# Cross-attention on eight cores: where row scores begin, rows of one round, and when high parts are sent

## The chip, the cores and the metric

The kernel runs on the 8 cores of one Trainium2 chip, as one program on eight sets of data; no core waits for another. A core has TensorE (PE, with its weight loads as PEld), VectorE (DVE), ScalarE (ACT), GpSimd (POOL) and SyncE (SP, which here only issues DMAs). The time is the device time in microseconds of the slowest core, and lower is better.

## The reference, cut to what matters

```
q = hidden_state @ Wq + bq            # 32 heads of 32
k = encoder_hidden_state @ Wk + bk    # 8 key groups of 32, 4 query heads to each
v = encoder_hidden_state @ Wv + bv
scores = einsum(q, k) / sqrt(32) + mask
attn = softmax(scores, axis=-1)
out = einsum(attn, v) @ Wo + bo + hidden_state
return layernorm(out) * gamma + beta   # over the last axis
```

All is float32, with 4 batches of 1024 query rows, 1024 keys and a model width of 1024. The mask handed in is all zero; the kernel finds that out while it runs, and takes the branch without a mask.

## The kernel before, in words

**Tiling.** Each core takes half of one batch: 512 query rows (four tiles `t` of 128) against all 1024 keys (eight tiles `s` of 128). A product of float32 quality is made of high and low parts: ScalarE rounds a tile to its high part, VectorE subtracts to get the low part, and TensorE adds up high x high, high x low and low x high. For the scores the three products are stacked along the contraction: `q_stack` holds the rows (high, high, low) of a query tile, `k_stack` the rows (high, low, high) of the keys, 96 rows in all. Two more rows of `q_stack` hold the high and the low part of the negated row maximum, against ones in `k_stack`, so that the second score comes out with the maximum subtracted.

**Stages.** First the key projection, with the query projection `m` = 0 inside it (lines 382 to 399), then query projection 1 and the value projection (lines 433 to 456), then part of query projection 2 (457 to 459), then eight rounds `x`, one per key group, of eight steps `s` (523 to 557), then the output projection (575 to 591) and the layer norm.

**Rows.** Before a round can begin, the row maxima of its key group must be known. They come from a first score, row by row: a row (x, r) is one query tile and one head, r = 0 to 15. `score_q` (line 401) makes it, with two matmuls into one of two PSUM buffers `sc_q`, taken in turn; `maximum` on VectorE (line 818) adds the mask and reduces it. So row r waits until row r - 2 has been reduced (line 416). Row 0 of a group also waits for its queries, for the high and low parts of its keys, and so on (lines 404 to 413); row 1 waits for the negated maxima of the group before (line 415), as these pass through the same PSUM buffer: `turn_max` transposes the maxima on TensorE (line 422), `read_max` on ScalarE writes their high part (line 662), `low_max` on VectorE the low part (line 837). The 16 rows of group 0 and 7 of group 1 are spread over the value projection and query projection 2, by `V_ROWS` (line 55: per key tile `t`, three counts after 8, 16 and 24 matmuls) and `Q2_ROWS`. After that each round makes 16 rows for the groups to come, by `ROWS_AT` (line 51: per round, a count for each of the eight steps), seven rows ahead (`LEAD`).

**A step of a round.** TensorE makes four scores of a key tile against 512 query rows (`score_k`, line 461), ScalarE takes their exponentials (line 684), TensorE multiplies those of the step before with the values (`times_v`, line 475), then come the rows of this step and, in steps 6, 7, 0 and 1, a quarter of a later query projection (six matmuls, `begin_ahead`, line 513, after the first row of the step); from round 5 on, steps 6 and 7 have no projection left. Step 5 also holds `turn_max` (line 541) and, on VectorE, the scaling of the last round's output (lines 843 to 865).

**Sums of the exponentials.** GpSimd adds the key tiles of a round up in a chain, in halves (`add`, lines 753 to 770), ten half adds, then two more of the last key tiles after VectorE has added a pair of tiles (`add_pair`, line 869, in step 0 of the next round). From round 5 on the chain is shorter (`ADDS`, line 61).

**SyncE's order of sends** is written by hand (lines 316 to 360). `stack_q(m)` (line 296) copies a projected query tile into `q_stack`, with twelve DMAs: eight of the high part, four of the low part, from `q_out_hi` (ScalarE, line 613) and `q_out_lo` (VectorE, line 787). `store_max(x)` (line 306) copies the two parts of the negated maxima. In round x SyncE does `stack_q(x + 2)`, one load of `wq`, and `store_max(x + 1)`. A DMA issue holds the queue for some 0.6 us.

Of the kernel before, what the change touches and what calls it, by code (L numbers as in the profile page):

```python
# [29 lines left out]
CT = H // P  # L30
TT = CH // P
ST = L // P
# [15 lines left out]
Q_AT = (6, 7, 0, 1)  # L48
Q_OUT_AT, WQ_HI_AT, WQ_LO_AT = 1, 7, 2

ROWS_AT = [(1, 3, 2, 2, 1, 2, 2, 3)] * 5 + [(1, 3, 2, 2, 1, 3, 2, 2), (1, 2, 2, 2, 2, 0, 0, 0), (0,) * 8]
LEAD = 7
Q_FIRST = 3

V_ROWS = ((0, 0, 0), (0, 0, 0), (1, 1, 1), (1, 1, 1), (1, 1, 1), (1, 1, 1), (1, 1, 1), (1, 1, 1))
Q2_ROWS = (3, 2)
EARLY_ROWS = 12
K_FIRST = 4
# [11 lines left out]
def wait(engine, semaphore, value):  # L70

    if value > 0:
        engine.wait_ge(semaphore, value)
# [8 lines left out]
def f32(ap):  # L82
    return ap.bitcast(F32)
# [7 lines left out]
def ahead(x, s):  # L91

    at = [LEAD + sum(ROWS_AT[x][:s]) + r for r in range(ROWS_AT[x][s])]
    return [(x + 1 + a // ROWS, a % ROWS) for a in at if x + 1 + a // ROWS < NX]


def first_rows(kind, n, part):

    places = [("q", 2, p, c) for p, c in enumerate(Q2_ROWS)]
    for t in reversed(range(ST)):  # L100
        places = [("v", t, p, c) for p, c in enumerate(V_ROWS[t])] + places
    at = 0
# [6 lines left out]
def cross_attention(nc, xT, x_rows, ctxT, mask, maskT, wq, wk, wv, bq, bk, bv, wo, bo, gamma, beta, identity, out):  # L109
# [3 lines left out]
    with ExitStack() as st:  # L113
# [92 lines left out]
        q_out1, q_out2, k_out1, k_out2, v_added = sem("q_out1"), sem("q_out2"), sem("k_out1"), sem("k_out2"), sem("v_added")  # L206
# [6 lines left out]
        max_turned, max_high, max_ready = sem("max_turned"), sem("max_high"), sem("max_ready")  # L213
# [34 lines left out]
        def max_rows(x):  # L248

            return slice(0, ROWS) if x % 2 == 0 else slice(MAX_WIDE - ROWS, MAX_WIDE)  # L250
# [7 lines left out]
        def _(sp):  # L258
# [36 lines left out]

            def stack_q(m):

                sp.wait_ge(q_out2, m + 1)
                if m == 0:
                    sp.wait_ge(k_projected, 4)  # L300
                wait(sp, k_scored, EXPS * (m - 2))
                for row, part in enumerate((q_out_hi, q_out_hi, q_out_lo)):
                    for h in range(HEADS):
                        sp.dma_start(f32(q_stack[m % 3][row * D:(row + 1) * D, h]), f32(part[h * D:(h + 1) * D])).then_inc(q_loaded[m % 3], 16)  # L304

            def store_max(x):

                sp.wait_ge(max_ready, x + 1)
                for part in range(2):
                    sp.dma_start(f32(q_stack[x % 3][R3 + part:R3 + part + 1]).rearrange("o h (t l) -> o (h t) l", l=P),  # L310
                                 f32(neg_max_t[max_rows(x), part])).then_inc(nm_loaded[x % 3], 16)

# [6 lines left out]
            sp.wait_ge(kv_lo_done, 3 * CT)  # L319
            sp.dma_start(bv_r[:], bv.partition_broadcast(P)).then_inc(bv_in, 16)  # L320
            stack_q(0)
            sp.wait_ge(x_lo_done, X_PIECES)
            sp.wait_ge(k_out2, 2)
# [6 lines left out]
            stack_k_lo(1)  # L330
            load_mask(3)
            stack_q(1)
            for i in range(2, 4):
                stack_k_hi(i)
            for i in range(2, 5):
                stack_k_lo(i)
            load_wq(3)
            store_max(0)
            for x in range(NX):
                if x + 2 < NX:  # L340
# [22 lines left out]
        def _(pe):  # L363
# [18 lines left out]
            for k in range(CT):  # L382
# [11 lines left out]
                for i in range(4):  # L394
                    m, f = divmod(i, 2)
# [26 lines left out]
            def turn_max(x):  # L422

                pe.wait_ge(q_maxed, ROWS * (x + 1))
                start = x % 2 * ROWS
                nc.tensor.transpose(sc_q[1][0:MAX_WIDE, 0:P], row_max[:, start:start + MAX_WIDE], ident[:]).then_inc(max_turned, 1)

            def score_rows(*place):
                for x, r in first_rows(*place):
                    score_q(x, r)  # L430
# [5 lines left out]
            for t in range(ST):  # L436
                if t in (2, 3):
                    pe.wait_ge(q_out2, t - 1)
                wait(pe, v_added, t - 3)
                keys = slice(t * P, (t + 1) * P)  # L440
                terms = [(k, a, w) for k in range(CT) for a, w in ((ctx_hi, wv_hi), (ctx_hi, wv_lo), (ctx_lo, wv_hi))]
                for n, (k, a, w) in enumerate(terms):
                    last = nc.tensor.matmul(v_bank(t), a[:, k, keys], w[:, k], start=n == 0, stop=n == len(terms) - 1)  # L443
                    if n == len(terms) - 1:
                        last.then_inc(v_projected, 1)
                    if n % CT == CT - 1:
                        score_rows("v", t, n // CT)
                    if t == ST - 1 and n == CT - 1:
                        pe.wait_ge(v_added, 6)
                        pe.wait_ge(ones_set, 1)  # L450
                        pe.wait_ge(mask_summed, NC * TT)
                        nc.tensor.matmul(out_ps[0:D, 0:TT * NC], ones[:], mask_abs[:], start=True, stop=True).then_inc(mask_met, 1)
                    if t == ST - 1 and n == 2 * CT - 1:
                        pe.wait_ge(consts_set, 2)
                        pe.wait_ge(consts_in, 48)
                        turn_max(0)
# [603 lines left out]
```

## Time and profile before

| what | us |
|---|---|
| median of 3 runs (lowest to highest) | 382.26 (381.64 to 382.26) |
| the profiled execution, device time | 382.0 |
| its span, first to last instruction, slowest core (core 2) | 380.2 |
| spans of cores 0 to 7 | 379.6, 378.1, 380.2, 379.0, 378.7, 379.7, 379.3, 378.4 |
| busy: PE, DVE, POOL, ACT (of 380.2) | 357.5, 296.4, 224.2, 204.8 |

The profile is of one execution; a page shows its slowest core. Times in rows count from that core's first instruction. An engine's busy time includes matmuls that overlap, as their ends are modelled. In a row of the order of time, the bracket at its end gives the idle time of that engine just before, and what ended it.

### The profile page before, as it was taken

What the parts mean: (1) busy time and instruction counts of PE and PEld (TensorE: products, weight loads), DVE (VectorE), ACT (ScalarE), POOL (GpSimd) and SP (SyncE); (2) the same over time, 40 slices, a digit from 0 to 9 for tenths busy, and PEclk for the clock granted to TensorE, in tenths of its full rate; (3) what the DMA queues carried; (4) which work ended last, traced back from release to release, by engine and by line L of the source; (5) the groups of instructions that cost most, each with busy time, mean ns of one, the idle gap of its engine ahead of it and who ended that gap; (6) DMA issues with size and microseconds to landing.
All of it is one profiled execution on the core that took longest, in us unless ns stands there. A gap on an engine that the chain in (4) does not pass through costs nothing.

```text
span 380.2 us, 5142 instructions; the slowest of 8 cores (378.1 to 380.2 us)
## 1 busy us (share of the span) xinstructions
PE 357.5 (94%) x1826; PEld 219.0 (58%) x1826; DVE 296.4 (78%) x432; ACT 204.8 (54%) x364; POOL 224.2 (59%) x93
## 2 busy tenths in 40 slices
PE   1999999979989999999999999999899999999992
PEld 1878899855456546546544653664344333478881
DVE  2496569985958997997999799797796549994974
ACT  3575583315756666666666666466575787530000
POOL 0000510000997999799799799979949949950000
PEclk9999999999999999999999999999899999999997
DMA  6999886300320130040022002003495330000121
GB/s 185 271 297 279 225 233 144 105 3 2 73 69 0 44 98 3 7 131 3 1 71 71 2 22 64 0 2 83 124 278 209 91 134 2 0 0 2 55 110 55
DMA packets 15740, 33.72 MB, mean 89 GB/s; under 512 B 3296, under 2 KB 4832, under 8 KB 15456
## 3 DMA queue, kind: packets, MB, share of 16 engines
q1 hardware_dynamic: 15712, 33.38, 30.9%
q8 instruction: 14, 0.23, 0.3%
q14 instruction: 14, 0.11, 0.1%
HBM read 22.75 MB, written 2.10 MB: 65 GB/s over the span
## 4 chain that ended last, share of the span: by engine, by line
PE 70%; DVE 13%; SPq 6%; issue 5%; DMA 4%; ACT 1%; DVEq 0%
PE sc_q L418 14%; PE sc_k L472 13%; PE out_misc L483 12%; PE out_misc L377 9%; DVE junk L833 4%; SPq L304 4%; PE out_misc L443 3%; PE sc_k L377 3%; PE sc_q L563 3%; PE out_misc L563 3%; PE sc_k L563 3%; PE sc_k L443 3%; DMA x_raw<-xT 3%; PE sc_q L392 2%; DVE wo_hi L883 1%
## 5 line engine op out<-in xcount | busy, mean ns | idle before, releaser
L757 POOL TENSOR_TENSOR probs<-probs 128x1024 f32<-128x1024 f32 x84 | 204.8, 2458 | 72.0 <-PE out_misc L483 55.8
L833 DVE CUSTOM_DVE_ANT_0 junk<-sc_q,mask_q 128x1024 bf16<-128x1024 f32 x122 | 145.4, 1219 | 35.5 <-PE sc_q L418 32.6
L684 ACT ACTIVATE probs<-sc_k 128x512 f32<-128x512 f32 x236 | 128.4, 597 | 81.7 <-PE sc_k L472 81.2
L472 PE MATMUL sc_k<-q_stack,k_stack 98*128 98x512 f32 x236 | 84.7, 435 | 1.0 <-ACT probs L684 1.0
L418 PE MATMUL sc_q<-k_stack,q_stack 96*128 96x512 f32 x256 | 77.3, 403 | 6.0 <-DVE row_max L833 2.8
L472 PEld LDWEIGHTS sc_k<-q_stack,k_stack 98*128 98x128 f32 x236 | 40.1, 190 | 62.4 <-ACT probs L684 53.7
L483 PE MATMUL out_misc<-probs,v_sb 128*32 128x512 f32 x512 | 69.1, 612 | 0.1
L418 PEld LDWEIGHTS sc_q<-k_stack,q_stack 96*128 96x128 f32 x256 | 45.4, 189 | 21.1 <-DVE row_max L833 6.6
L750 POOL MEMSET k_stack<- 2x8192 f32 x1 | 6.9, 6940 | 41.8 <-DVE wv_lo L811 41.8
L874 DVE TENSOR_TENSOR probs<-probs 128x1024 f32<-128x1024 f32 x14 | 24.8, 1804 | 5.0 <-PE out_misc L483 5.0
L483 PEld LDWEIGHTS out_misc<-probs,v_sb 128*32 128x32 f32 x512 | 10.2, 108 | 20.5 <-issue 19.8
L392 PE MATMUL sc_q<-ctx_hi,wk_hi 128*128 128x512 f32 x32 | 13.6, 426 | 7.6 <-ACT ctx_hi L629 7.6
L377 PE MATMUL out_misc<-x_hi,wq_hi 128*128 128x512 f32 x48 | 18.9, 394 | 0.0
L377 PE MATMUL out_misc<-x_hi,wq_lo 128*128 128x512 f32 x48 | 18.9, 394 | 0.0
L783 DVE TENSOR_TENSOR wq_lo<-wq_raw,wq_hi 128x1024 fp32r<-128x1024 f32 x8 | 16.3, 2038 | 3.2 <-ACT wq_hi L605 3.2
L377 PE MATMUL out_misc<-x_lo,wq_hi 128*128 128x512 f32 x48 | 18.8, 391 | 0.0
L744 ACT ACTIVATE std<-mv,eps 128x1 f32<-128x1 f32 x4 | 1.2, 296 | 31.3 <-DVE mv L984 31.3
L805 DVE TENSOR_TENSOR ctx_lo<-ctx_raw,ctx_hi 128x512 fp32r<-128x512 f32 x16 | 10.9, 692 | 7.7 <-ACT ctx_hi L629 7.6
L629 ACT ACTIVATE ctx_hi<-ctx_raw 128x512 fp32r<-128x512 f32 x16 | 10.1, 633 | 8.4 <-DMA ctx_raw<-ctxT 7.9
L563 PE MATMUL sc_q<-over_probs,k_stack 128*128 128x512 f32 x60 | 14.1, 392 | 0.3 <-DVE over_probs L890 0.3
L392 PE MATMUL sc_q<-ctx_hi,wk_lo 128*128 128x512 f32 x32 | 13.4, 419 | 0.0
L563 PEld LDWEIGHTS sc_q<-over_probs,k_stack 128*128 128x128 f32 x60 | 11.2, 188 | 3.1 <-DVE over_probs L890 0.8
(110 smaller groups left out, 474.0 us busy)
## 6 DMA issues: line engine op xcount, KB each, us to landing
ctx_raw<-ctxT SPq DMA_DIRECT2D x16, 256.0 KB, 9.2
wq_raw<-wq SPq DMA_DIRECT2D x8, 512.0 KB, 4.0
q_stack<-q_out_hi SPq DMA_DIRECT2D x64, 64.0 KB, 2.0
wo_raw<-wo SPq DMA_DIRECT2D x8, 512.0 KB, 12.1
x_raw<-xT SPq DMA_DIRECT2D x4, 512.0 KB, 10.8
mask_q<-mask SPq DMA_DIRECT2D x4, 512.0 KB, 12.7
q_stack<-q_out_lo SPq DMA_DIRECT2D x32, 64.0 KB, 2.0
x_res<-x_rows SPq DMA_DIRECT2D x1, 2048.0 KB, 10.9
```

Source lines behind the costliest of these rows:

```text
L377: last = nc.tensor.matmul(q_bank(m), (wq_hi, wq_lo)[w][wq_slot(m)][:, k], a[:, k], start=n == 0, stop=n == len(terms) - 1)
L392: nc.tensor.matmul(bank[2 * m + f], w[:, k, m * P:(m + 1) * P], ctx_hi[:, k, keys], start=k == 0 and n == 0, stop=False)
L418: last = nc.tensor.matmul(sc_q[r % 2][:, f * CH:(f + 1) * CH], q_stack[x % 3][0:R3, h, t * P:(t + 1) * P], k_stack[0:R3, x, f * CH:(f + 1) ...
L443: last = nc.tensor.matmul(v_bank(t), a[:, k, keys], w[:, k], start=n == 0, stop=n == len(terms) - 1)
L472: nc.tensor.matmul(k_bank(x, s, h), k_stack[0:R, x, s * P:(s + 1) * P], q_stack[x % 3][0:R, h], start=True, stop=True).then_inc(k_scored, 1)
L483: last = nc.tensor.matmul(out_ps[h * D:(h + 1) * D], v_sb[:, s, x * D:(x + 1) * D], probs[:, s, h], start=s == 0, stop=s == ST - 1, tile_p ...
L563: last = nc.tensor.matmul(tiles[t][:, cols], o_split[:, g, a, rows], (wo_first, wo_second)[w][g][:, cols], start=g == 0 and i == 0, stop=g ...
L684: nc.scalar.activation(probs[:, s, h], k_bank(x, s, h), ACT.Exp).then_inc(exp_done, 1)
L757: nc.gpsimd.tensor_tensor(flat(to)[:, cols], flat(tile)[:, cols], flat(to)[:, cols], ALU.add).then_inc(key_added, 1)
L783: nc.vector.tensor_tensor(wq_lo[wq_slot(m)][:], wq_raw[:], f32(wq_hi[wq_slot(m)][:]), ALU.subtract).then_inc(wq_lo_done, 1)
L833: nc.vector.tensor_tensor_reduce(out=(early_junk if early and r % 2 else junk[r % 2])[:], in0=sc_q[r % 2][:], in1=mask_q[:, t], scale=1.0, ...
L874: nc.vector.tensor_tensor(flat(ST - 1)[:, cols], flat(ST - 2)[:, cols], flat(ST - 1)[:, cols], ALU.add).then_inc(pair_added, 1)
```

## The change

Four edits. The schedule of rows in the value projection (`V_ROWS`) begins one row sooner: group 0 starts at the end of key tile 1 instead of after the first eight matmuls of key tile 2, and the last tile has one row fewer, with none after its second eight matmuls; the number of rows is the same. `turn_max(0)` is issued one matmul sooner. Round 5 gets the row counts of rounds 0 to 4: two rows in step 5 and three in step 7, instead of three and two. `stack_q` waits for the high part alone and sends it, and waits for the low part ahead of the last four DMAs; `store_max` likewise sends the high part of the maxima once it is written.

```diff
--- before.py
+++ after.py
@@ -48,11 +48,11 @@
 Q_AT = (6, 7, 0, 1)
 Q_OUT_AT, WQ_HI_AT, WQ_LO_AT = 1, 7, 2
 
-ROWS_AT = [(1, 3, 2, 2, 1, 2, 2, 3)] * 5 + [(1, 3, 2, 2, 1, 3, 2, 2), (1, 2, 2, 2, 2, 0, 0, 0), (0,) * 8]
+ROWS_AT = [(1, 3, 2, 2, 1, 2, 2, 3)] * 6 + [(1, 2, 2, 2, 2, 0, 0, 0), (0,) * 8]
 LEAD = 7
 Q_FIRST = 3
 
-V_ROWS = ((0, 0, 0), (0, 0, 0), (1, 1, 1), (1, 1, 1), (1, 1, 1), (1, 1, 1), (1, 1, 1), (1, 1, 1))
+V_ROWS = ((0, 0, 0), (0, 0, 1), (1, 1, 1), (1, 1, 1), (1, 1, 1), (1, 1, 1), (1, 1, 1), (1, 0, 1))
 Q2_ROWS = (3, 2)
 EARLY_ROWS = 12
 K_FIRST = 4
@@ -295,18 +295,20 @@
 
             def stack_q(m):
 
-                sp.wait_ge(q_out2, m + 1)
+                sp.wait_ge(q_out1, m + 1)
                 if m == 0:
                     sp.wait_ge(k_projected, 4)
                 wait(sp, k_scored, EXPS * (m - 2))
                 for row, part in enumerate((q_out_hi, q_out_hi, q_out_lo)):
+                    if row == 2:
+                        sp.wait_ge(q_out2, m + 1)
                     for h in range(HEADS):
                         sp.dma_start(f32(q_stack[m % 3][row * D:(row + 1) * D, h]), f32(part[h * D:(h + 1) * D])).then_inc(q_loaded[m % 3], 16)
 
             def store_max(x):
 
-                sp.wait_ge(max_ready, x + 1)
-                for part in range(2):
+                for part, written in enumerate((max_high, max_ready)):
+                    sp.wait_ge(written, x + 1)
                     sp.dma_start(f32(q_stack[x % 3][R3 + part:R3 + part + 1]).rearrange("o h (t l) -> o (h t) l", l=P),
                                  f32(neg_max_t[max_rows(x), part])).then_inc(nm_loaded[x % 3], 16)
 
@@ -450,7 +452,7 @@
                         pe.wait_ge(ones_set, 1)
                         pe.wait_ge(mask_summed, NC * TT)
                         nc.tensor.matmul(out_ps[0:D, 0:TT * NC], ones[:], mask_abs[:], start=True, stop=True).then_inc(mask_met, 1)
-                    if t == ST - 1 and n == 2 * CT - 1:
+                    if t == ST - 1 and n == 2 * CT - 2:
                         pe.wait_ge(consts_set, 2)
                         pe.wait_ge(consts_in, 48)
                         turn_max(0)
```

## Rows read from the trace of the kernel before

**Rows 1.** Span and mean granted TensorE clock of three cores

```profile
core 1: 378.1 us, clock 0.994
...
core 2: 380.2 us, clock 0.988
...
core 5: 379.7 us, clock 0.990
```

**Rows 2.** Core 2, GpSimd in order of time: start, duration, instruction, [idle before]

```profile
94.57 25.07 POOL L757 TENSOR_TENSOR probs<-probs 128x1024 f32<-128x1024 f32 x10 [45.42 <-PE out_misc L483]
...
154.27 30.00 POOL L757 TENSOR_TENSOR probs<-probs 128x1024 f32<-128x1024 f32 x12 [2.30 <-DVE probs L874]
...
251.15 29.10 POOL L757 TENSOR_TENSOR probs<-probs 128x1024 f32<-128x1024 f32 x12 [2.30 <-DVE probs L874]
```

**Rows 3.** Core 3, GpSimd in order of time

```profile
93.59 25.09 POOL L757 TENSOR_TENSOR probs<-probs 128x1024 f32<-128x1024 f32 x10 [44.58 <-PE out_misc L483]
...
250.08 29.10 POOL L757 TENSOR_TENSOR probs<-probs 128x1024 f32<-128x1024 f32 x12 [2.30 <-DVE probs L874]
```

**Rows 4.** Core 2, instructions of line 874 (pair adds): shortest/median/longest ns

```profile
L874 DVE TENSOR_TENSOR probs<-probs x14: 1211/1224/2944, 118.5 to 306.4; 128x1024 f32<-128x1024 f32 x14
```

**Rows 5.** Core 3, TensorE in order of time, round 1

```profile
123.24 0.73 PE L418 MATMUL sc_q<-k_stack,q_stack 96*128 96x512 f32 x2 [0.39 <-DVE row_max L833]
```

**Rows 6.** Core 2, all engines in order of time, round 0

```profile
92.12 0.69 ACT L613 ACTIVATE q_out_hi<-out_misc,bq_c 128x512 fp32r<-128x512 f32 x1 [0.99 <-PE out_misc L377]
...
95.03 0.75 DVE L787 SCALAR_TENSOR_TENSOR q_out_lo<-out_misc,bq_c,q_out_hi 128x512 fp32r<-128x512 f32 x1
...
105.88 1.21 PE L418 MATMUL sc_q<-k_stack,q_stack 96*128 96x512 f32 x4 [1.21 <-DMA q_stack<-q_out_lo]
```

**Rows 7.** Core 2, DMA issues at 48.1 to 48.6: size, us from issue to landing

```profile
k_stack<-k_out_lo SPq DMA_DIRECT2D x1, 128.0 KB, 2.4
```

**Rows 8.** Core 5, SyncE and TensorE in order of time, value projection

```profile
47.16 0.57 SPq L294 DMA_DIRECT2D k_stack<-k_out_lo  x1
...
49.26 0.28 PE L443 MATMUL out_misc<-wv_hi,ctx_lo 128*128 128x256 f32 x1
...
50.34 0.63 PE L418 MATMUL sc_q<-k_stack,q_stack 96*128 96x512 f32 x2
```

**Rows 9.** Core 2, SyncE and TensorE in order of time, value projection

```profile
48.20 0.59 SPq L294 DMA_DIRECT2D k_stack<-k_out_lo  x1
...
50.64 0.70 PE L418 MATMUL sc_q<-k_stack,q_stack 96*128 96x512 f32 x2
```

**Rows 10.** Core 2, TensorE in order of time, end of the value projection

```profile
74.70 0.28 PE L426 MATMUL sc_q<-ident,row_max 128*80 128x128 f32 x1
...
76.42 0.73 PE L418 MATMUL sc_q<-k_stack,q_stack 96*128 96x512 f32 x2 [0.49 <-DVE neg_max_t L840]
```

**Rows 11.** Core 2, TensorE in order of time, round 5, step 5

```profile
267.10 0.73 PE L418 MATMUL sc_q<-k_stack,q_stack 96*128 96x512 f32 x2 [0.15 <-DVE neg_max_t L840]
268.83 1.04 PE L418 MATMUL sc_q<-k_stack,q_stack 96*128 96x512 f32 x2 [1.00 <-DVE row_max L833]
```

**Rows 12.** Core 2, all engines in order of time, query projection 2

```profile
78.39 1.10 PE L418 MATMUL sc_q<-k_stack,q_stack 96*128 96x512 f32 x4
...
80.49 0.73 PE L418 MATMUL sc_q<-k_stack,q_stack 96*128 96x512 f32 x2 [1.01 <-DVE row_max L833]
```

**Rows 13.** Core 1, TensorE in order of time, round 5, step 7

```profile
273.79 1.09 PE L418 MATMUL sc_q<-k_stack,q_stack 96*128 96x512 f32 x4
```

**Rows 14.** Core 2 twice, core 1: stretch, busy of PE PEld DVE ACT POOL, then clock

```profile
77.00:122.00 45.00, 41.40 (x199) 23.82 (x198) 32.96 (x51) 23.03 (x42) 24.56 (x11) 1.00 0.12 31
269.10:272.40 3.30, 3.30 (x12) 0.89 (x11) 2.56 (x5) 1.08 (x2) 3.16 (x2) 0.50 0.38 120
...
269.10:272.40 3.30, 3.30 (x21) 1.74 (x24) 2.63 (x5) 2.44 (x5) 3.16 (x3) 1.00 1.17 323
```

**Rows 15.** Core 1, GpSimd in order of time

```profile
250.32 30.13 POOL L757 TENSOR_TENSOR probs<-probs 128x1024 f32<-128x1024 f32 x12 [2.30 <-DVE probs L874]
```

## The prediction, before the changed kernel was run

> **What bounds the kernel now.** I read the page first. TensorE (PE) is the busiest engine by far, so I listed its pauses after the projections one by one, from the order of time. Next came the cores, because the metric is the slowest of eight: core 2 sets it with 380.2 us, core 5 follows with 379.7, and core 1 is the fastest with 378.1 and a better granted clock [rows 1]. The profiled execution took 382.0 us, so 1.8 us lie around the span. It is 0.26 us under the median of 382.26, and the three runs spread over 0.6 us; all sums below are made against 382.0.
>
> The third view is GpSimd (POOL) in order of time, and it decides most. In a middle round its twelve half adds run back to back for 30.0 us, then it idles 2.30 us for VectorE (DVE), and the next group begins: 32.3 us a round [rows 2]. From its first add to the group that begins in round 5 it is 156.58 us on core 2 and 156.49 on core 3 [rows 2, 3], though the two cores pause TensorE in quite different places. So GpSimd sets the pace of rounds 0 to 4, and a pause of TensorE inside them is filled from slack. The link is the pair add on VectorE (L874): alone it takes 1.21 us, but at the longest it takes 2.94, as the first of a pair stands until GpSimd's chain has ended, and the row maxima are queued behind it [rows 4]. On core 3, which waits little for its queries in round 0, TensorE waits 0.39 us in round 1 for a row maximum behind that pair [rows 5]. After the chain of round 5 GpSimd has one add fewer and waits for TensorE: from there to the end TensorE and VectorE are the path.
>
> Two stretches can therefore give or lose time: what lies ahead of GpSimd's first add, and what follows round 5's middle.
>
> **The change, part by part.** *High parts of queries sent when written.* In round 0 ScalarE has the high part at 92.81 (92.12 + 0.69); VectorE writes the low part, behind two row maxima, by 95.78; SyncE starts its twelve sends after that, and row 0 of key group 2 waits 1.21 us for them [rows 6]. Now eight sends start about 2.9 us sooner, and all twelve end about as much sooner. SyncE only waits in front of the last four instead; behind it stand one load of wq and two sends of maxima, and they move up. Read from TensorE alone, this is worth the 1.21 us. The equal distances of [rows 2, 3] say that it is worth 0: the 1.21 us come back as waits behind the pair add. I take 0, being what the whole stretch shows and not one pause, and keep -1.2 as the end of the range. The Trainium skill (SBUF — State Buffer, Who interferes with whom) speaks against this part as well: a VectorE operation with two SBUF inputs and a GpSimd one that reads SBUF exclude each other, and whichever starts first blocks the other to its end. By that rule the sum is 0 for this part, by TensorE's pause alone it is -1.21; the pair adds of [rows 4] agree with the rule. Where the stall goes: into round 1, steps 0 and 1, as on core 3.
>
> *High parts of maxima sent when written.* Two sends per round; the first one leaves one VectorE operation sooner. No pause of TensorE in this trace ends with a landing of maxima, so this is 0 either way. Its cover is the three steps of a round between the sends and the score that reads them; without these it would be worth that one operation, some 0.3 us a round.
>
> *Rows one sooner in the value projection.* The work is the same 18 rows and 192 matmuls, so only pauses count. Row (0,0) moves ahead of the first eight matmuls of key tile 2. On core 5 the low part of key group 0 is issued at 47.16 and takes about 2.4 us [rows 7, 8], landing at 49.5 to 49.6. The last matmul of tile 1 starts at 49.26, so TensorE reaches the row at 49.38 and waits some 0.2 us, where it waited for nothing [rows 8]. On core 2 that send leaves at 48.20 and lands at 50.6, and row (0,0) starts at 50.64, at that landing, already now [rows 7, 9]. Moved up by eight matmuls (0.96 us), it starts no sooner; TensorE stands 0.96 us longer. At the other end the 0.49 us pause in front of row (1,1), which waits for the negated maxima, goes: their turn (74.70) comes two blocks of matmuls after row (0,15) instead of one, and about nine matmuls stand between the turn and the row as before, but with the maxima of round 0 done sooner [rows 10]. The wq split of 1.2 us on VectorE shifts by one row, beside both. Sum: +0.96 - 0.49, less about 0.1 for the turn's own short wait, is +0.4 on core 2; +0.2 - 0.5 is -0.3 on core 5. Ends: -0.5 (no wait at the row) and +0.5. All of it reaches GpSimd's first add, and so the end.
>
> *Rows of round 5.* Step 5 has three rows in a row now, and the third, (7,2), waits 1.00 us until VectorE has done the first [rows 11]. With the change the third row goes to step 7, as in other rounds. But in rounds 0 to 4 six matmuls of a query projection stand between the first and second row of step 7, and round 5 has none left to project. Three rows back to back cost a pause wherever two buffers hold them: in the query stage before round 0 the third starts 2.10 us after the first and pauses 1.01 [rows 12]. On core 1 the last row of step 7 begins at about 274.3 (second of the two from 273.79) [rows 13]. After the change: without (7,2), step 6 starts some 1.7 us sooner; its second row waits for the maximum of (7,1), done at about 269.7; step 7's first row comes near 272.2 and its third 2.1 later, at 274.3. So the pause moves and the row is worth 0 (ends -1.0, all of it gained, and +0.1).
>
> The clock is the gain. On core 2 the granted clock is 0.50 (1.2 instead of 2.4 GHz) from 269.1 to 272.4, right after pauses of 0.15 and 1.00; on core 1 it stays at 1.00 [rows 11, 14]. From round 5's group on GpSimd to the end core 2 needs 380.2 - 251.15 = 129.05 us, core 1 needs 378.1 - 250.32 = 127.78 [rows 1, 2, 15]: the half clock costs 1.27 us. The moved pause stands alone, and alone the 1.01 and 1.21 us of [rows 6, 12] were followed by no fall: from 77 to 122 the clock is 1.00 [rows 14]. So I take -1.3 (ends -1.3 and 0).
>
> Sum on core 2: 382.0 + 0.4 + 0 + 0 - 1.3 = 381.1. If no core gets its keys as late as core 2, core 5 is the slowest: 379.7 - 0.3 - 1.3 + 1.8 = 379.9.
>
> **The rivals.** *The sends count.* If the pair add has room to move, round 0's 1.21 is gained too: 379.9. For it: TensorE's pause. Against: the equal distances. *The clock falls all the same.* The pause moved to (7,6) is as long as the one at (7,2), and something small beside it would do: 381.1 + 1.3 = 382.4, no change that can be told. For it: the fall came after just such a pause. Against: the two pauses above that it did not follow. The Trainium skill (TensorE: Matmul & The Clock Gate, What's actually happening) holds that the watch on activity runs freely and isn't set by the kernel's start, so which cores are hit is partly chance; core 1, spared after the same pause, agrees. *Slower: the clock falls at row (0,0).* On a core with late keys TensorE now stands 1.2 us there, more than the two pauses that came before the fall in round 5. The stretch at 0.50 was 3.3 us long [rows 14]; in the value projection, where TensorE has no slack, half of that is lost: 381.1 + 1.7 = 382.8, slower than 382.0 by 0.2%. It decides where the low keys land a full 1.2 us after tile 1's last matmul, as on core 2; on core 5 it is 0.2.
>
> **How the numbers follow.** A measurement of this kernel can tell about 0.2%, 0.76 us. Forecast (either slowest core) 0.62, the sends count 0.08, the clock falls all the same 0.22, slower at row (0,0) 0.08. Below 381.24 lie the first two but for a few hundredths: faster 0.66. Within 0.2% lie the second clock case and those hundredths, 0.25; slower 0.09. The range of 379.5 to 382.5 runs from the low cases at 379.9, with 0.4 for the ends of the value projection, to the clock case.
>
> **What would show it.** Right: no 0.50 clock near 269 to 276 on any core; a pause of about 1 us before (7,6) at step 7 in place of (7,2); sends of queries some 3 us sooner with no pause at (2,0), but one near (2,10) or (3,1); GpSimd's first add to round 5's group still 156.5; no pause at (1,1), and 0.2 to 1.2 us at (0,0). Wrong: GpSimd's distance falls by 0.5 or more (then the sends count); the clock at 0.50 in another place; or no pause at (7,6), so that round 5 is shorter by another 1.0.

## The result, and the profile of the changed kernel

The changed kernel took 379.69 us in the median of five runs (379.66 to 381.27), against 382.26 (381.64 to 382.32) for the kernel before beside it: a ratio of 0.995 [0.9931, 0.9969]. Two more comparisons gave 380.66 against 382.20, 0.9958 [0.9943, 0.9972], and 380.17 against 381.51, 0.9965 [0.9952, 0.9979]. So it is faster by 0.35 to 0.5 %, which is 1.3 to 1.9 us of 382. The medians themselves lie 2.6, 1.5 and 1.3 us apart: in the first comparison the median passes over the 381.27, and the means are 380.04 and 382.03. Here and below, runs in the chip's slower state, in which a whole die has a low clock, are left out. The forecast was 381.1, made against 382.0, so 0.9 us faster.

First the cores of the changed kernel. The profiled execution is the slowest of the first five (381.27 us). Lines of the kernel after have numbers higher by 2 than before.

```profile
core 1: 377.0 us, clock 0.995
core 2: 377.6 us, clock 0.996
...
core 5: 376.4 us, clock 0.994
core 6: 379.5 us, clock 0.997
```

No core has the low clock that cores 2 and 5 have in [rows 1]. Core 6 is the slowest because its value projection starts at 45.17 us, on the others at 41.8 to 43.5: that is loading, ahead of everything that the change touches. The mean of the eight spans is 377.4, where it was 379.1.

The clock, in the windows of core 2 (busy PE, PEld, DVE, ACT, POOL, then clock), for the stretches of [rows 14]:

```profile
77.00:122.00 45.00, 42.58 (x204) 24.64 (x203) 34.68 (x53) 24.24 (x45) 26.77 (x11) 1.00 0.11 31
268.50:271.90 3.40, 3.27 (x17) 1.49 (x16) 3.09 (x6) 2.14 (x4) 3.26 (x3) 1.00 0.85 251
271.90:275.30 3.40, 2.38 (x13) 1.38 (x16) 2.53 (x5) 1.25 (x3) 3.26 (x2) 1.00 1.01 270
```

It stays at 1.00 (2.4 GHz) in round 5, where it was 0.50 (1.2 GHz), and so on all eight cores; before, six of eight fell there for 3.41 us.

TensorE of core 2 in order of time, at the rows that the prediction spoke of:

```profile
49.41 0.70 PE L420 MATMUL sc_q<-k_stack,q_stack 96*128 96x512 f32 x2 [0.27 <-issue]
...
74.22 0.27 PE L428 MATMUL sc_q<-ident,row_max 128*80 128x128 f32 x1
...
75.40 0.63 PE L420 MATMUL sc_q<-k_stack,q_stack 96*128 96x512 f32 x2
...
103.43 1.10 PE L420 MATMUL sc_q<-k_stack,q_stack 96*128 96x512 f32 x4
...
123.00 0.73 PE L420 MATMUL sc_q<-k_stack,q_stack 96*128 96x512 f32 x2 [0.41 <-DVE row_max L835]
...
274.06 0.73 PE L420 MATMUL sc_q<-k_stack,q_stack 96*128 96x512 f32 x2 [1.02 <-DVE row_max L835]
```

In order: row (0,0) waits 0.27; the low part of its keys was sent at 46.95 and took 2.4 us. Row (1,1) at 75.40 waits for nothing, where it waited 0.49 [rows 10]. Row (2,0) at 103.43 waits for nothing, where it waited 1.21 [rows 6]. Instead (2,10) waits 0.41 behind the pair add, as core 3 did at a like place [rows 5]. The last row, (7,6), waits 1.02, as (7,2) did [rows 11].

GpSimd of core 2, in order of time, against [rows 2]:

```profile
93.49 26.08 POOL L759 TENSOR_TENSOR probs<-probs 128x1024 f32<-128x1024 f32 x10 [44.47 <-PE out_misc L485]
120.73 29.98 POOL L759 TENSOR_TENSOR probs<-probs 128x1024 f32<-128x1024 f32 x12 [1.16 <-DVE probs L876]
153.01 29.96 POOL L759 TENSOR_TENSOR probs<-probs 128x1024 f32<-128x1024 f32 x12 [2.30 <-DVE probs L876]
...
249.82 12.18 POOL L759 TENSOR_TENSOR probs<-probs 128x1024 f32<-128x1024 f32 x5 [2.30 <-DVE probs L876]
```

From its first add to round 5's group it now takes 249.82 - 93.49 = 156.33 us; it took 156.58. Core 2's 380.2 - 377.6 = 2.6 us thus split into 1.08 ahead of GpSimd's first add (94.57 to 93.49), 0.25 in rounds 0 to 4, and 1.27 from round 5's group to the end (129.05 to 127.78). Of the 1.08, 0.42 is loading: the value projection starts at 43.24, before at 43.66. The 1.27 is the difference that the prediction took between a core that falls and one that does not; what it consists of is shown below, at the pause that moved.

Why the sends give so little shows in the first of these rows. The pair adds of that stretch, line 876 of core 2 (shortest, median, longest ns):

```profile
L876 DVE TENSOR_TENSOR probs<-probs x10: 1209/2054/3399, 116.0 to 248.5; 128x1024 f32<-128x1024 f32 x10
```

VectorE reaches round 0's pair add (116.0) so early that its first half starts ahead of GpSimd's tenth half add. GpSimd's ten adds stretch from 25.07 [rows 2] to 26.08, its idle time shrinks from 2.30 to 1.16, and the next group starts at the same distance but for 0.13. The second half of the pair stands for 3.40 us. The Trainium skill (SBUF — State Buffer, Who interferes with whom) says that of two such operations the one issued first holds the shared port for its whole length and the other stands still; the trace agrees, with 1.01 us of stretch on one side and 3.40 against 1.21 on the other.

### The profile page after: what moved, and what is told of

Read it like the earlier page. It is cut to its first block, busy times and chain, and to the rows that moved or that the text cites. A ratio compares the mean times of both kernels' runs of the same rounds, so it can differ in the third digit from the quotient of the medians.

```text
span 379.5 us, 5142 instructions; the slowest of 8 cores (375.9 to 379.5 us)
## 1 busy us (share of the span) xinstructions
PE 355.5 (94%) x1826; PEld 217.9 (57%) x1826; DVE 298.3 (79%) x432; ACT 204.7 (54%) x364; POOL 226.2 (60%) x93
## 4 chain that ended last, share of the span: by engine, by line
PE 68%; DVE 18%; issue 7%; DMA 3%; SPq 3%; ACT 1%; DVEq 0%
PE sc_q L420 14%; PE sc_k L474 13%; PE out_misc L485 11%; PE out_misc L379 7%; DVE junk L835 7%; DMA x_raw<-xT 3%; PE sc_k L445 3%; PE out_misc L445 3%; PE sc_q L565 3%; PE out_misc L565 3%; PE sc_k L565 3%; PE sc_k L379 2%; PE sc_q L394 2%; DVE wo_hi L885 1%; DVE probs L876 1%
## 5 line engine op out<-in xcount | busy, mean ns | idle before, releaser
L485 PE MATMUL out_misc<-probs,v_sb 128*32 128x512 f32 x512 | 68.2, 604 | 0.1
L876 DVE TENSOR_TENSOR probs<-probs 128x1024 f32<-128x1024 f32 x14 | 26.7, 1942 | 5.0 <-PE out_misc L485 5.0
L746 ACT ACTIVATE std<-mv,eps 128x1 f32<-128x1 f32 x4 | 1.2, 295 | 31.2 <-DVE mv L986 31.2
```

Source lines behind the costliest of these rows:

```text
L485: last = nc.tensor.matmul(out_ps[h * D:(h + 1) * D], v_sb[:, s, x * D:(x + 1) * D], probs[:, s, h], start=s == 0, stop=s == ST - 1, tile_p ...
L876: nc.vector.tensor_tensor(flat(ST - 1)[:, cols], flat(ST - 2)[:, cols], flat(ST - 1)[:, cols], ALU.add).then_inc(pair_added, 1)
```

## The experiments

The theory going in was this: a core gains 1.3 where the clock held at 0.50 in round 5, 0.2 to 0.4 from the value projection, and next to nothing from the sends, as GpSimd sets the pace. Rivals: the sends count; the moved pause counts; the half clock comes back in another place. The mean of all core spans is given beside the median, since the slowest of eight cores depends on rare events. "Low" counts core spans with a mean clock of 0.990 or less; every profiled core so low had a 0.50 stretch inside the rounds or the value projection. The count is too small where a fall left the mean higher: three profiled cores that fell in the rounds had 0.992. By the scatter of single executions, the difference of two mean spans has a standard error of about 0.1 us.

| kernel | median us | ratio to before | mean core span (before) | low (before) |
|---|---|---|---|---|
| rows of round 5 alone | 381.44 | 0.9983 [0.9959, 1.0008] | 378.90 (379.24) | 4 of 96 (125 of 280) |
| value projection alone | 382.68 | 1.0002 [0.9981, 1.0024] | 378.99 (379.24) | 50 of 96 |
| sends alone | 381.75 | 0.9979 [0.9959, 0.9999] | 378.93 (379.24) | 38 of 88 |
| change, step 7's third row in step 4 | 381.93 | 0.998 [0.9959, 1.0001] | 379.31 (379.24) | 36 of 96 |
| the change again | 380.66 | 0.9958 [0.9943, 0.9972] | 378.24 (379.21) | 1 of 88 (73 of 184) |
| change with late sends | 381.40 | 0.998 [0.9962, 0.9997] | 378.61 (379.21) | 4 of 96 |
| change, half of GpSimd's columns | 377.44 | 0.9883 [0.9857, 0.991] | 375.10 (379.21) | 0 of 48 |
| the same with late sends | 379.80 | 0.9938 [0.9915, 0.9961] | 376.51 (379.21) | 2 of 56 |
| change, that row in round 6 | 380.62 | 0.9968 [0.9955, 0.998] | 378.14 (379.10) | 1 of 72 (59 of 136) |
| change, row (0,0) sooner still | 381.63 | 1.0 [0.9982, 1.0019] | 378.99 (379.10) | 3 of 96 |
| the change again | 380.17 | 0.9965 [0.9952, 0.9979] | 377.56 (378.66) | 1 of 40 (36 of 72) |
| change, keys sent by ScalarE | 380.00 | 0.9954 [0.9941, 0.9968] | 377.16 (378.66) | 0 of 40 |

**One part at a time.** Rows of round 5 alone:

```diff
-ROWS_AT = [(1, 3, 2, 2, 1, 2, 2, 3)] * 5 + [(1, 3, 2, 2, 1, 3, 2, 2), (1, 2, 2, 2, 2, 0, 0, 0), (0,) * 8]
+ROWS_AT = [(1, 3, 2, 2, 1, 2, 2, 3)] * 6 + [(1, 2, 2, 2, 2, 0, 0, 0), (0,) * 8]
```

> Only the rows of round 5 as in other rounds. Theory (the clock is the gain): the pause of 1.0 us goes from row (7,2) to row (7,6), no core has the clock at 0.50 inside round 5, and from GpSimd's first group of round 5 to the end it is 127.8 us on every core in place of 129.0 on most: 1.2 to 1.3 us faster than before. Rival (the pause itself is gained): no pause before (7,6) and 2.2 to 2.5 us faster. Rival (the clock fell for another reason, as the sends): 0.50 is still seen near 269 and the time is that of before.

No profiled core fell in the rounds; (7,6) waits 1.02 on all eight. In the timed runs the low spans go from 125 of 280 to 4 of 96: this edit, and neither of the other two below, removes the fall after round 5's step 5. The expected 1.2 to 1.3 us did not come: the median is 0.9 lower, with an interval that still holds 1, and the mean span 0.34. From round 5's group to the end it is 127.8 to 128.5 us on all cores, where cores that fell needed 129.0; but fewer than half of the spans before were low. Core 2, TensorE in round 5, against [rows 11]:

```profile
266.35 0.74 PE L418 MATMUL sc_q<-k_stack,q_stack 96*128 96x512 f32 x2 [0.15 <-DVE neg_max_t L840]
...
274.62 0.73 PE L418 MATMUL sc_q<-k_stack,q_stack 96*128 96x512 f32 x2 [1.02 <-DVE row_max L833]
```

The 0.15 in front of (7,1) is there as before, and the long pause comes 8 us later instead of 1.7.

The value projection alone:

```diff
-V_ROWS = ((0, 0, 0), (0, 0, 0), (1, 1, 1), ..., (1, 1, 1), (1, 1, 1))
+V_ROWS = ((0, 0, 0), (0, 0, 1), (1, 1, 1), ..., (1, 1, 1), (1, 0, 1))
-                    if t == ST - 1 and n == 2 * CT - 1:
+                    if t == ST - 1 and n == 2 * CT - 2:
```

> Only the value projection's rows and the earlier turn. Theory: from the first matmul of the value projection to GpSimd's first add 50.0 to 50.3 us in place of 50.5, on a core with late keys 50.6 to 50.9; the clock still falls after (7,2) on most cores; 0.2 to 0.5 us faster than before, which the timing can hardly tell from nothing. Rival (a pause of 1.2 us at row (0,0) also lets the clock fall): 0.50 near 50 on a core, and slower by 1 us or more.

From the first value matmul to GpSimd's first add it is 50.0 to 50.4 us, against 50.5 before (50.9 on core 2): 0.25 less in the mean span. The median does not follow, as the falls stay (50 of 96 spans). The two lines of this edit were not tried apart. One core showed something new. Core 6, TensorE in order of time, then its windows, then GpSimd:

```profile
105.42 1.21 PE L418 MATMUL sc_q<-k_stack,q_stack 96*128 96x512 f32 x4 [1.27 <-DMA q_stack<-q_out_lo]
```

```profile
105.00:106.50 1.50, 1.08 (x5) 0.89 (x6) 0.16 (x1) 0.09 (x1) 1.50 (x1) 1.00 0.66 109
106.60:110.00 3.40, 3.40 (x13) 0.99 (x12) 2.12 (x4) 1.09 (x2) 3.26 (x3) 0.50 0.27 98
110.00:114.00 4.00, 4.00 (x22) 2.32 (x20) 2.43 (x4) 2.17 (x4) 4.00 (x2) 1.00 0.00 0
```

```profile
94.04 25.03 POOL L757 TENSOR_TENSOR probs<-probs 128x1024 f32<-128x1024 f32 x10 [45.54 <-PE out_misc L483]
121.96 4.74 POOL L757 TENSOR_TENSOR probs<-probs 128x1024 f32<-128x1024 f32 x2 [2.89 <-DVE probs L874]
127.96 25.10 POOL L757 TENSOR_TENSOR probs<-probs 128x1024 f32<-128x1024 f32 x10 [1.27 <-PE out_misc L483]
...
252.20 9.64 POOL L757 TENSOR_TENSOR probs<-probs 128x1024 f32<-128x1024 f32 x4 [2.30 <-DVE probs L874]
```

The 1.27 us wait for late queries at row (2,0), which every kernel with late sends can have, was followed by 3.4 us at 0.50. TensorE falls behind by more than GpSimd's slack holds: GpSimd idles 2.89 and then 1.27, and its distance to round 5's group is 158.16 instead of 156.5. So that pause alone is filled from slack, but with the half clock behind it it is not.

The sends alone:

```diff
-                sp.wait_ge(q_out2, m + 1)
+                sp.wait_ge(q_out1, m + 1)
...
+                    if row == 2:
+                        sp.wait_ge(q_out2, m + 1)
...
-                sp.wait_ge(max_ready, x + 1)
-                for part in range(2):
+                for part, written in enumerate((max_high, max_ready)):
+                    sp.wait_ge(written, x + 1)
```

> Only the earlier sends of queries and maxima. Theory (GpSimd sets the pace of rounds 0 to 4): the pause before (2,0) goes, one of 0.4 us comes before (2,10), GpSimd's first add to its group of round 5 stays at 156.3 to 156.6 us, the clock still falls in round 5, and the time is that of before within 0.2 us. Rival (the sends count): that distance shrinks by 1 us or more and so does the time.

The pause at (2,0) is gone on all cores, 0.41 appears at (2,10), and GpSimd's distance is 156.3 to 156.4 where it was 156.5 to 156.6: a gain of 0.2. The median is 0.6 lower, more than the 0.2 expected, and the mean span 0.31; what there may be beyond GpSimd's 0.2 is within the scatter. In round 5 the clock falls as before, on three of the eight profiled cores. Core 5, in the windows:

```profile
264.00:269.40 5.40, 4.24 (x24) 1.93 (x27) 5.33 (x11) 2.90 (x7) 5.26 (x3) 1.00 0.22 60
269.50:272.80 3.30, 3.30 (x12) 1.42 (x5) 1.53 (x4) 1.75 (x4) 3.16 (x3) 0.50 1.01 308
```

The cores with such a stretch end 285.3 to 285.6 after GpSimd's first add, those without one 284.0 to 284.2, in one and the same execution: 1.3 us.

The three parts add up: 0.34 + 0.25 + 0.31 = 0.90 of mean span, beside 0.97 for the whole. The time moves by more, 1.3 to 1.9, because it goes by the slowest of eight cores: in each of the 84 executions of the kernel before beside the runs of the table, at least one core was low, and in 69 the slowest was.

**The sends, taken out of the change.** The edits of the last diff are undone, the others stay.

```diff
-                sp.wait_ge(q_out1, m + 1)
+                sp.wait_ge(q_out2, m + 1)
...
-                for part, written in enumerate((max_high, max_ready)):
-                    sp.wait_ge(written, x + 1)
+                sp.wait_ge(max_ready, x + 1)
+                for part in range(2):
```

> The change with the sends of queries and maxima late, as before; the rows of the value projection and of round 5 as changed. Theory (the sends are given back, but for 0.15 us): 0.1 to 0.3 us above the changed kernel on the cores where the clock holds at row 0 of key group 2, GpSimd's first add to round 5's group 156.5, and only on a core where the half clock follows that row's pause (1.0 to 1.3 us) some 1.6 us more, 158.1. As the slowest of eight cores counts and one such core is enough, the median then lies 0.5 to 1.5 above the changed kernel. Rival (the sends count on every core): 1.2 above it, and 157.5 on every core. Second rival (the sends are worth nothing at all): equal times, 156.4.

Beside it the changed kernel itself:

> The changed kernel once more, on the chip of the next three. If its first timing is typical: 379.7 to 380.4 us, 0.994 to 0.996 of the kernel before, no half clock in the rounds on any core, GpSimd's first add to round 5's group 156.3 to 156.45 us. If the profiled execution of 381.3 was the typical one, 381 and 0.998.

The changed kernel gave 380.66, GpSimd's distance 156.30 to 156.44 on its eight cores and no fall in the rounds. With late sends it is 381.40, 0.74 more, and 156.48 to 156.64 on seven cores: 0.2 more. On core 3 it is 158.31. That core's TensorE, then its windows:

```profile
105.22 1.56 PE L418 MATMUL sc_q<-k_stack,q_stack 96*128 96x512 f32 x4 [1.43 <-DMA q_stack<-q_out_lo]
```

```profile
100.00:105.80 5.80, 3.98 (x20) 1.67 (x19) 3.25 (x7) 3.53 (x7) 5.66 (x3) 1.00 0.50 124
105.90:109.20 3.30, 3.30 (x13) 1.02 (x11) 2.38 (x4) 1.09 (x2) 3.16 (x3) 0.50 0.26 94
```

The first theory held in its numbers. The sends are worth 0.2 on every core, and some 1.8 on the rare core that would have fallen at (2,0). Core 2 of the same execution paused 1.28 there and kept its clock.

**Is it GpSimd that hides the pause?** Half the columns of each of its adds are left out, so the sums of the exponentials are incomplete:

```diff
-                    cols = slice(i * HEADS * CH // ADD_PIECES, (i + 1) * HEADS * CH // ADD_PIECES)
+                    cols = slice(i * HEADS * CH // ADD_PIECES, (2 * i + 1) * HEADS * CH // (2 * ADD_PIECES))
```

> The changed kernel, with half of the columns of each of GpSimd's half adds left out, so the sums of the exponentials are incomplete. Theory (GpSimd sets the pace of rounds 0 to 4): GpSimd is idle a third of a round or more, a round takes 30.8 to 31.0 us instead of 31.2, what TensorE is busy in one, and the time falls by 1 to 2 us in all, to 378 to 379. Rival (TensorE sets the pace already): no change, 379.7 to 380.4.

And the same with the sends late:

> The same with the sends late, as before. Theory (the pause at row 0 of key group 2 is given back only because GpSimd sets the pace): now 0.8 to 1.3 us above the kernel with half adds and early sends, on every core and from round 0 on. Rival (the pause is given back by TensorE's own order, behind the pair add, whatever GpSimd does): equal, within 0.3.

The first took 377.44, 3.2 under the changed kernel, more than the 1 to 2 expected. I had taken a window of 31.2 us, which I had cut myself, for a round; a round is 32.3 us, and became 31.9. In the windows of core 1 TensorE is the next bound, 32.02 busy of 32.20:

```profile
126.00:158.20 32.20, 32.02 (x167) 17.51 (x169) 27.12 (x43) 20.37 (x38) 16.52 (x13) 1.00 0.17 45
```

So GpSimd is ahead of TensorE as the bound by 0.4 us a round and no more. On core 1, rounds 0 to 4 together are 2.2 us shorter than in the changed kernel, and another 0.5 is gained after the start of round 7, where GpSimd's adds are halved too. With the sends late, core 1 of that kernel shows:

```profile
105.19 1.19 PE L418 MATMUL sc_q<-k_stack,q_stack 96*128 96x512 f32 x4 [1.13 <-DMA q_stack<-q_out_lo]
```

The end comes 282.1 to 282.75 after GpSimd's first add on seven cores, with early sends 281.1 to 281.4; on core 2, which fell to 0.50 after a pause of 1.53, it comes at 285.14. On the seven cores that is 1.3 later in the mean, as expected (0.8 to 1.3). The median, 379.80, is 2.4 higher: in four of the seven runs one core stands 1.1 to 2.3 us above the next, as core 2 does here. The theory held: without GpSimd's slack the pauses (0.90 to 1.35 on those seven cores) are paid in full, and the rival (TensorE's own order gives it back) is out.

**The pause that moved.** Two other places for the third row of round 5's step 7. In step 4:

```diff
-ROWS_AT = [(1, 3, 2, 2, 1, 2, 2, 3)] * 6 + [(1, 2, 2, 2, 2, 0, 0, 0), (0,) * 8]
+ROWS_AT = [(1, 3, 2, 2, 1, 2, 2, 3)] * 5 + [(1, 3, 2, 2, 2, 2, 2, 2), (1, 2, 2, 2, 2, 0, 0, 0), (0,) * 8]
```

> The changed kernel, with round 5's third row in step 4 instead of step 7, so that no step of it has three rows without a projection between them. Theory (the 1.0 us pause before (7,6) is on the path): the pause goes and (7,0) finds its queries loaded, since the sends are sooner: 0.6 to 1.0 us faster than the changed kernel, 2.5 to 2.9 faster than before. Rival (VectorE is the bound in steps 5 to 7, and the pause only comes elsewhere): within 0.3 us of the changed kernel.

381.93, worse than the change: the mean span is that of the kernel before. The pause at (7,6) is gone, but on all eight cores a row of round 5's step 5 waits 1.76 to 1.79 for the negated maxima, which VectorE has late behind the additional row. Core 1:

```profile
266.77 1.21 PE L420 MATMUL sc_q<-k_stack,q_stack 96*128 96x512 f32 x4 [1.77 <-DVE neg_max_t L842]
...
281.08 0.73 PE L420 MATMUL sc_q<-k_stack,q_stack 96*128 96x512 f32 x2 [0.65 <-DVE row_max L835]
```

And the clock fell on three cores (0, 2 and 4), near 268 to 271.

This kernel also shows what the 1.3 us of a fallen core are. From round 5's group to the end all eight of its cores need 128.9 to 129.7 us, the five that kept their clock no less than the three that fell. The change with late sends has such a core too: core 5 kept its clock in all rounds and needs 128.95, core 4 needs 127.77. Core 4 and then core 5 of that kernel, GpSimd's last half add of round 5 and VectorE's first pair add:

```profile
276.65 3.38 POOL L757 TENSOR_TENSOR probs<-probs 128x1024 f32<-128x1024 f32 x1
276.38 1.41 DVE L874 TENSOR_TENSOR probs<-probs 128x1024 f32<-128x1024 f32 x1
...
276.99 2.38 POOL L757 TENSOR_TENSOR probs<-probs 128x1024 f32<-128x1024 f32 x1
276.99 3.46 DVE L874 TENSOR_TENSOR probs<-probs 128x1024 f32<-128x1024 f32 x1
```

On core 4 the pair add starts 0.27 ahead of GpSimd's add; then come a row maximum and the second pair add, and all is done 31.2 us after the group. On core 5 it comes no sooner than GpSimd's add and stands until that has ended; the row maximum and the second pair add follow it, and all is done at 32.5. In all twelve profiles of kernels with all of GpSimd's columns (96 cores, the kernel before among them), the pair add starts ahead on 74 cores, and these end 127.65 to 128.54 after the group; it starts behind on 22, and these end at 128.93 to 129.67. Of the 22, 16 had fallen in round 5 and six had not; of the 74 none had. So on a core that falls, the loss is that of the order of the two adds: a fall puts VectorE's pair add 1.3 to 1.4 us behind GpSimd's, and once it is behind by anything at all, the same 1.2 or so are lost. No run changed this order by itself.

Then in round 6:

```diff
+ROWS_AT = [(1, 3, 2, 2, 1, 2, 2, 3)] * 5 + [(1, 3, 2, 2, 1, 2, 2, 2), (2, 2, 2, 2, 2, 0, 0, 0), (0,) * 8]
...
+    lead = LEAD - (x == NX - 2)
+    at = [lead + sum(ROWS_AT[x][:s]) + r for r in range(ROWS_AT[x][s])]
```

> The changed kernel with the third row of round 5's step 7 moved on into the first step of round 6 (two rows there instead of one). Theory (the pause of 1.02 us at that row lies on the path, since no projection stands between the rows): no pause at row (7,6), and the end 0.5 to 1.0 us sooner after GpSimd's first add, 283.2 to 283.8 instead of 284.15 to 284.9; mean span of the cores 377.2 to 377.8 where the changed kernel had 378.2. Rival (VectorE, with the pair add and the row maxima, sets the end of round 5): the pause comes elsewhere, in round 6, and the end stays within 0.2. Third possibility: later by 0.5 to 1.2, as when that row was moved ahead to step 4.

The rival held: the end stays at 284.13 to 284.20 after GpSimd's first add on all cores. Core 1, TensorE, then VectorE in the windows:

```profile
279.32 0.73 PE L421 MATMUL sc_q<-k_stack,q_stack 96*128 96x512 f32 x2 [0.48 <-DVE row_max L836]
280.47 0.73 PE L421 MATMUL sc_q<-k_stack,q_stack 96*128 96x512 f32 x2 [0.41 <-DVE row_max L836]
```

```profile
269.00:276.00 7.00, 5.83 (x11) 1.00 0.92 270
276.00:283.00 7.00, 7.00 (x9) 1.00 0.99 321
```

VectorE is busy without a gap from 276 to 283, so the 1.02 come back as 0.48 and 0.41. Busy counts the time in which its pair adds stand: the first takes 2.7 us, 1.2 alone, and the second is done 31.3 us after the group, in the changed kernel 31.2, as in both it stands until GpSimd's last add has ended. The pause at (7,6) costs nothing by itself, and none of the three places for the row gains what it shows.

**The price of late keys.** Row (0,0) eight matmuls sooner still, so that all cores wait for the keys as a late core does:

```diff
-V_ROWS = ((0, 0, 0), (0, 0, 1), (1, 1, 1), ..., (1, 1, 1), (1, 0, 1))
+V_ROWS = ((0, 0, 0), (0, 1, 0), (1, 1, 1), ..., (1, 1, 1), (1, 0, 1))
```

> The changed kernel with row (0,0) of the value projection eight matmuls sooner still, all other rows where they are. It stands for a core with late keys: the row waits for the low part of the keys on all cores, by about 1.0 to 1.3 us where the changed kernel waits 0.0 to 0.3. Theory (only TensorE's pause counts there): first value matmul to GpSimd's first add 0.7 to 1.0 longer on every core, 50.7 to 51.2, mean span 378.9 to 379.3, the clock at 1.00 around 48 to 60 on nearly all cores. Rival (my slower case: the half clock follows that pause): 0.50 for 3.4 us on most cores near 50, 1.7 us more, mean span 380 to 381 and slower than the kernel before. Second rival (the wait is given back behind row 1's maxima): no change, within 0.2.

The row waits 0.97 to 1.65, the first value matmul to GpSimd's first add takes 50.86 to 51.56 us (the change: 49.92 to 50.26), and the clock stays at 1.00 behind it on all eight cores. Core 5, in the windows:

```profile
46.00:50.00 4.00, 2.44 (x21) 2.24 (x19) 0.68 (x2) 1.40 (x2) 3.05 (x1) 1.00 0.68 161
50.00:58.00 8.00, 7.91 (x57) 7.49 (x58) 6.29 (x13) 7.80 (x9) 0.00 (x0) 1.00 1.02 217
```

So this pause is paid in full, about 1.0, and eats the gain of the whole change; the half clock did not come with it here. It can: core 5 of the kernel with the row in round 6 had its keys 2.0 us late. Its windows:

```profile
49.50:51.40 1.90, 0.00 (x0) 0.00 (x0) 1.41 (x3) 1.88 (x3) 0.00 (x0) 1.00 0.89 190
52.80:56.10 3.30, 3.30 (x14) 3.06 (x14) 2.14 (x4) 3.23 (x4) 0.00 (x0) 0.50 1.04 235
```

It needed 53.4 us to GpSimd's first add where its neighbours needed 49.9 to 50.6, and was the slowest core by 2.5 (381.1). Of this some 1.5 is the half clock's, since a wait of 1.65 without it gave 51.56 (core 5 above).

**A version for the late keys.** In the second profile of the changed kernel, core 4, VectorE (first line) has written all four low parts of the keys by 44.98, 2.4 us before SyncE comes to send the first. Both engines in order of time:

```profile
42.26 2.72 DVE L818 SCALAR_TENSOR_TENSOR k_out_lo<-sc_q,bks_c,k_out_hi 128x512 fp32r<-128x512 f32 x4
...
43.61 2.49 SPq L306 DMA_DIRECT2D q_stack<-q_out_lo  x4
46.20 1.17 SPq L287 DMA_DIRECT2D k_stack<-k_out_hi  x2
47.41 0.60 SPq L294 DMA_DIRECT2D k_stack<-k_out_lo  x1
```

Each send holds SyncE's queue for 0.6 us. ScalarE stands idle there, so it takes the three sends of keys:

```diff
             sum_mask(0)
+            act.wait_ge(x_lo_done, X_PIECES)
+            act.wait_ge(k_out2, 2)
+            for row in (0, 2):
+                act.dma_start(f32(k_stack[row * D:(row + 1) * D, 0]), f32(k_out_hi[0:D, 0])).then_inc(k_hi_loaded[0], 16)
+            halves = len(K_LO_SETS[0])
+            act.dma_start(f32(k_stack[D:2 * D, 0:4 * halves - 3:4]), f32(k_out_lo[0:D, 0:halves])).then_inc(k_lo_loaded[0], 16)
...
-            sp.wait_ge(k_out2, 2)
-            stack_k_hi(0)
-            stack_k_lo(0)
```

> The changed kernel with the three sends of key group 0 issued by ScalarE, which stands idle there, and no longer by SyncE behind its twelve sends of queries. Theory (row (0,0) waits for keys that are written some 2.7 us before SyncE comes to send them): the keys land 2 us sooner, the row waits for nothing on any core, 0.1 to 0.3 less in the mean span (377.9 to 378.1), and cores with a wait of 0.6 to 2.0 us are gone, so the median is 0.2 to 0.8 under the changed kernel's. Rival (the queries land as late as the keys, and the row waits for them): the wait stays within 0.2 of what it was, equal times. Second rival (what ScalarE then does later costs as much): the projections or GpSimd's first add come later, equal or slower by up to 1.7.

Beside it, once more, the changed kernel:

> The changed kernel once more, beside the next one on the same chip: 380.2 to 381.0 us, 0.9945 to 0.997 of the kernel before, mean span of the cores 378.0 to 378.4.

Core 4 with the keys sent by ScalarE, all engines in order of time:

```profile
44.02 0.62 ACTq L654 DMA_DIRECT2D k_stack<-k_out_lo  x1
...
49.27 0.63 PE L417 MATMUL sc_q<-k_stack,q_stack 96*128 96x512 f32 x2
```

The keys leave at 44.02, and row (0,0) waits for nothing, on all eight cores; in the changed kernel beside it the eight waited 0.00 to 0.94. From the first value matmul to GpSimd's first add it is 49.6 to 49.9 us instead of 49.9 to 50.9, and the mean span falls by 0.40. The median is 380.00 against 380.17, less than the 0.2 to 0.8 expected: the intervals overlap, so the time alone does not tell the two apart; the waits do.

## Why the forecast came out as it did

**The clock, -1.3: right on a core that falls, but not by the path that the sum had.** No core falls in round 5, the edit of its rows alone does that, and the difference is 1.27 on core 2 and 1.3 between the cores of one execution. The moved pause stands at (7,6), as said, on all cores. But the text took the 1.27 for what the half clock costs. The rows show it as what is lost when VectorE's pair add comes behind GpSimd's last add of round 5, by a fall or without one, so GpSimd's chain still counts after round 5's middle, where the text looked at TensorE alone. As a term of the time, -1.3 was too much: the edit alone gave 0.9 of the median.

**The row moved in round 5, 0: right, and for more reason than I gave.** I had kept -1.0 in case the pause should vanish. The kernel with the row in round 6 has no such pause and no gain: VectorE, with its pair adds standing behind GpSimd's chain, is the bound there.

**Sends of queries, 0: nearly right in size, wrong in what was left out.** GpSimd's distance fell by 0.2, the 1.21 were given back, at (2,10) and by the pair add that now starts first. But one sentence does not carry over: "alone the 1.01 and 1.21 us of [rows 6, 12] were followed by no fall". In that one profiled execution it was so. Pauses of 1.27, 1.43 and 1.53 at that same row (2,0) were followed by the half clock in three others, each on one core of eight, and then cost 1.6 and 1.8 us that GpSimd's slack does not hold (2.4 or more where GpSimd had half its columns). Taking the pause away takes away that chance too, and the sends were worth about 0.7 of the median, and 0.37 of the mean span, where they alone were taken out.

**The value projection, +0.4 on core 2 or -0.3 on core 5: the signs were right, the choice of core was not.** Alone it takes 0.25 off the mean span. The sum was made for a core with keys as late as core 2's, and that is one core in some executions (core 4 after, 0.72 at row (0,0)). The variant that the text gave for no late core, 379.9, is close to four of the five runs. This is the term that was mis-sized: +0.4 stood where -0.25 was measured. The forecast was a gain of 0.9 against 382.0; 1.3 to 1.9 were measured. This term is off by 0.65, the sends, put at 0, add to that, and the clock's term, too large for the slowest core of most executions, takes some of it back. That the sum came out as near as it did is partly luck.

**The rivals.** "The sends count" as a full 1.21 on each core is out: 0.2. "The clock falls all the same" is out for this pause. "Slower, by the fall at row (0,0)" names a mechanism that exists, seen once at a wait of 2.0, where it cost about 1.5, but eight cores with 0.97 to 1.65 did not show it, nor did one with 1.78 (core 6 of the change with late sends).

**The maxima, 0:** no run tells them apart from the queries, as both were always changed together.

## What to carry to other kernels

A pause that slack fills is only free while the clock holds: price the pause and the stretch at 1.2 GHz that may follow it apart from each other, and look at all cores of several executions before saying that it never follows. Where the slowest of eight cores is the time, a mishap on any one of them can set it, so the sum belongs to the distribution over cores and not to the slowest core of one profile. A loss that comes with a fall need not be the half clock's own: look for cores with the same loss and no fall. And a pause in front of the last engine's row says nothing of its worth until one knows which engine is busy without a gap behind it.

## What was not expected of the hardware

The fall to 0.50 is not set by the length of the pause before it alone. At row (2,0) 1.27 was followed by it on one core and 1.28 on another was not; at row (0,0) 1.65 and 1.78 were not and 2.0 was. With the third row of round 5 in step 4, a single pause of about 1.8 was followed by it on three cores and not on the other five. The Trainium skill (TensorE: Matmul & The Clock Gate, What's actually happening) has the watch on activity run freely, not set by the kernel's start, and that cores of one execution differ after like pauses agrees with it. In round 5 the fall came on six of eight cores after pauses of 0.15 and 1.00 us that stood 1.7 us apart, and on none where the 1.0 stood 8 us behind the 0.15; whether it is their nearness, or what TensorE does between them, no run here separates.

Two adds, one on VectorE and one on GpSimd, end a round 1.2 us sooner or later by which of them starts first, with nothing between in these profiles: round 7 starts 50.45 to 50.75 us after round 5's group on the 74 cores where VectorE's starts first, and 51.70 to 51.82 on the 22 others.

The last stores differ from core to core. The last of them took 2.0 us from issue to landing on core 0 and 2.65 on core 4 of the second profile of the change, which is nearly all of the 0.67 us by which these cores' ends differ, counted from GpSimd's first add.
